# A transformer layer with two top-2 expert FFNs: dense over all eight experts, or gathered by expert

## The chip, the cores and the metric

One Trainium2 chip, all 8 of its cores. Each core runs the same program on its own 4096 of the 32768 tokens; the cores exchange nothing. A core has TensorE (PE, with its weight loads as PEld), VectorE (DVE), ScalarE (ACT), GpSimd (POOL) and SyncE (SP, which here only issues DMAs). The metric is the device time of the slowest core in microseconds.

## The reference

```python
x = x + 0.5 * ffn(layernorm(x), gate_w, expert_w)
x = x + attn(layernorm(x), Wq, bq, Wk, bk, Wv, bv, Wo, bo)
x = x + 0.5 * ffn(layernorm(x), gate_w, expert_w)

def ffn(x):          # 8 experts, each one 1024x1024 matrix
    w, sel = top_k(x @ gate_w.T, 2);  w = softmax(w)
    return sum over the two chosen e of  w_e * (x @ expert_w[e].T)
def attn(x):         # 16 heads of 64, no token looks at another
    q, k = exp(-0.5*(x@Wq+bq)**2), exp(-0.5*(x@Wk+bk)**2)
    return (sum(q*k, per head) * (x@Wv+bv)) @ Wo + bo
```

The model width is 1024 and everything is given in float32; the kernels compute the matmuls in bf16. Both FFNs share the gate and the expert matrices.

## The kernel before, in words

The residual lies transposed in SBUF: a tile is 256 tokens, as 8 chunks of 128 model rows by 256 columns (`XT`, float32). A core works through 16 tiles, in 8 pairs; one tile of a pair is stream A, the other stream B, each with its own PSUM banks and buffers. All eight expert matrices stay in SBUF in bf16 (`Wexp`, 16.8 MB); the attention matrices do not fit beside them, and are read again for every tile from a bf16 copy in DRAM (`w_attn_bf`) in 16 blocks through a ring of 4 (`Wab`).

The FFN is dense. For every expert e, POOL multiplies the normalised tile by that expert's weight of each token (line 649, zero for six of the eight experts), and PE multiplies the product with the expert's matrix (line 297): 8 experts x 8 chunks x 8 output chunks = 512 matmuls with 256 moving columns for one tile and one FFN, all summed in four PSUM banks. DVE adds the banks to `XT` (line 462). The attention (lines 325 to 366) makes q, k, v and the output in 8 pieces each, also with 256 moving columns.

`run(heavy, chain)` sets the order of the work: every engine walks the same list of steps, in which the long stage of one stream (an FFN, an attention) is interleaved with the layernorm and gate of the other. Within an engine the order is fixed. The start stands ahead of all of that: the experts are loaded and cast by POOL's queue (line 627), the attention weights are cast and written back to DRAM (lines 632 and 687), and only then the first tile is loaded (line 665).

## Time and profile before

| | us |
|---|---|
| median of 3 runs | 3060.96 (3059.22 to 3061.32) |
| the profiled execution | 3058.9 |
| its span, slowest core | 3057.2 |
| the other cores | 3048.9 to 3056.8 |

A row of groups reads: line, engine, operation, output <- inputs, shapes, count, busy time in us and mean ns of one, then how long the engine had been idle ahead of these instructions and for whom. The mean ns of a matmul is longer than its share of the pipeline, since neighbours overlap; busy time divided by the count is the pace. In a row of windows the numbers in brackets are counts of instructions.

### The profile page before, as it was taken

Reading aid. Unit: us, or ns where it says so; the run is one execution under the profiler, and the core shown is the slowest. Engines: PE = TensorE matmul, PEld = TensorE weight load, DVE = VectorE, ACT = ScalarE, POOL = GpSimd, SP = SyncE. Lnnn points to the kernel's source line nnn. Section 1 sums busy time; section 2 is a strip of 40 time slices with the busy share of each in tenths; the row PEclk is TensorE's granted clock in tenths of the full one; section 3 lists DMA queues with packets and bytes.
Section 4 is the critical chain, followed back from the end, with each engine's and each line's share of the span. In section 5 each row is a group of like instructions: output and inputs, shape, how many; then the busy total and the mean of one; then the engine's idle time right before and its main releaser. Section 6 shows DMA issues by size and latency. Waiting matters only on the chain.

```text
span 3057.2 us, 57685 instructions; the slowest of 8 cores (3048.9 to 3057.2 us)
## 1 busy us (share of the span) xinstructions
PE 2619.8 (86%) x22240; PEld 2073.5 (68%) x22240; DVE 892.0 (29%) x1920; ACT 526.0 (17%) x1201; POOL 1196.4 (39%) x1059
## 2 busy tenths in 40 slices
PE   0029979998899979998899978999799988999799
PEld 0018757786678857787578856887577865778568
DVE  0012342214421352224422143122522244221530
ACT  0011231103211131112211031111211123110310
POOL 1015215560356405552155603553055512555045
PEclk9999999999999999999999999999999999999999
DMA  9960230104101050103201041011401032010500
GB/s 154 190 166 1 84 111 29 56 1 136 58 29 56 29 163 4 68 17 102 92 29 56 1 157 37 29 56 56 139 20 65 2 111 84 29 43 1 173 22 29
DMA packets 48313, 205.18 MB, mean 67 GB/s; under 512 B 6040, under 2 KB 6040, under 8 KB 42928
## 3 DMA queue, kind: packets, MB, share of 16 engines
q1 hardware_dynamic: 43920, 176.20, 17.0%
q0 software_dynamic: 4128, 25.30, 5.3%
q8 instruction: 185, 3.03, 0.4%
q14 instruction: 80, 0.66, 0.1%
HBM read 201.61 MB, written 25.17 MB: 74 GB/s over the span
## 4 chain that ended last, share of the span: by engine, by line
PE 72%; DVE 11%; another core or an unknown queue 4%; issue 3%; ACT 3%; DMA 3%; DVEq 2%; POOL 1%; ACTq 0%; SPq 0%; POOLq 0%
PE P L297 56%; PE P L349 4%; DVE yecB L412 2%; PE P L325 2%; PE P L366 2%; PE P L331 2%; PE P L233 2%; DVE yecA L412 1%; PE P L225 1%; DVE SAB L414 1%; DMA Wab<-w_attn 1%; PE P L277 1%; POOL yecA L649 1%; DMA w_attn_bf<-Wab 1%
## 5 line engine op out<-in xcount | busy, mean ns | idle before, releaser
L649 POOL TENSOR_TENSOR yecA<-SAA,SCA 128x512 bf16<-128x512 bf16 x512 | 589.8, 1156 | 1302.3 <-ACT SCA L587 874.3
L297 PE MATMUL P<-yecA,Wexp 128*128 128x256 bf16 x8192 | 934.6, 273 | 3.0 <-ACT SCA L587 1.9
L297 PE MATMUL P<-yecB,Wexp 128*128 128x256 bf16 x8192 | 921.1, 273 | 0.0
L297 PEld LDWEIGHTS P<-yecA,Wexp 128*128 128x128 bf16 x8192 | 784.6, 98 | 134.5 <-issue 43.6
L297 PEld LDWEIGHTS P<-yecB,Wexp 128*128 128x128 bf16 x8192 | 790.2, 98 | 118.0 <-issue 27.4
L649 POOL TENSOR_TENSOR yecB<-SAB,SCB 128x512 bf16<-128x512 bf16 x512 | 590.9, 1158 | 386.9 <-PE P L297 386.9
L462 DVE TENSOR_TENSOR XT<-XT,P 128x512 f32<-128x512 f32 x128 | 79.4, 682 | 692.2 <-PE P L297 692.2
L225 PE MATMUL P<-SAA,onescol 128*1 128x256 bf16 x192 | 25.8, 278 | 203.3 <-DVE SAA L385 202.8
L225 PEld LDWEIGHTS P<-SAA,onescol 128*1 128x1 bf16 x192 | 14.5, 84 | 212.8 <-issue 208.9
L325 PE MATMUL P<-SAB,Wab 128*128 128x256 bf16 x512 | 77.6, 302 | 52.1 <-DVE SAB L414 35.2
L536 ACT ACTIVATE yecA<-SAA 128x512 bf16<-128x512 bf16 x96 | 60.4, 629 | 325.8 <-PE P L233 184.4
L412 DVE TENSOR_TENSOR yecA<-SAA,mrbbA 128x512 bf16<-128x512 bf16 x96 | 78.9, 822 | 104.1 <-ACT mrbbA L561 96.2
L325 PEld LDWEIGHTS P<-SAB,Wab 128*128 128x128 bf16 x512 | 51.0, 107 | 75.3 <-issue 65.0
L412 DVE TENSOR_TENSOR yecB<-SAB,mrbbB 128x512 bf16<-128x512 bf16 x96 | 81.0, 844 | 60.1 <-ACT mrbbB L561 54.2
L396 DVE TENSOR_SCALAR MsbA<-P 1x256 f32<-1x256 f32 x24 | 9.8, 409 | 299.7 <-PE P L233 299.7
L536 ACT ACTIVATE yecB<-SAB 128x512 bf16<-128x512 bf16 x96 | 60.4, 629 | 157.8 <-PE P L233 154.8
L499 DVE SCALAR_TENSOR_TENSOR XT<-P,Bias,XT 128x256 f32<-128x256 f32 x128 | 61.2, 483 | 81.5 <-PE P L366 80.0
L349 PE MATMUL P<-SAB,Wab 128*128 128x256 bf16 x512 | 84.7, 321 | 0.2
L587 ACT CAST SCB<-P 128x256 bf16<-128x256 f32 x128 | 47.7, 372 | 195.2 <-PE P L277 186.8
L325 PE MATMUL P<-SAA,Wab 128*128 128x256 bf16 x512 | 66.3, 272 | 17.2 <-ACT yecA L603 10.3
L366 PE MATMUL P<-SCA,Wab 128*128 128x256 bf16 x512 | 60.3, 272 | 23.8 <-DVE XT L499 12.9
L396 DVE TENSOR_SCALAR MsbB<-P 1x256 f32<-1x256 f32 x24 | 9.8, 409 | 239.3 <-PE P L233 239.3
(129 smaller groups left out, 1961.9 us busy)
## 6 DMA issues: line engine op xcount, KB each, us to landing
Wab<-w_attn_bf SPq DMA_DIRECT2D x256, 512.0 KB, 4.2
Wexp<-w_exp POOLq DMA_DIRECT2D x8, 2048.0 KB, 49.2
XT<-x_in SPq DMA_DIRECT2D x16, 1024.0 KB, 6.1
x_out<-XT SPq DMA_DIRECT2D x16, 1024.0 KB, 4.0
Wab<-w_attn POOLq DMA_DIRECT2D x16, 512.0 KB, 11.5
w_attn_bf<-Wab SPq DMA_DIRECT2D x16, 512.0 KB, 9.1
id<-c_id POOLq DMA_DIRECT2D x1, 32.0 KB, 2.1
IND<-c_ind POOLq DMA_DIRECT2D x1, 32.0 KB, 2.6
```

Source lines behind the costliest of these rows:

```text
L225: pe.matmul(B3[0:1, 0:T], onescol[:, :], sa[:, c * T:(c + 1) * T], start=(c == 0), stop=(c == NCH - 1))
L233: pe.matmul(B3[32:33, 0:T], onescol[:, :], yec[:, slot * T:(slot + 1) * T], start=(c == 0), stop=(c == NCH - 1)).then_inc(St.sq_summed, 1)
L297: ins = pe.matmul(St.B[dj % 4][:, lo:lo + T], Wexp[:, ((e * NCH + c) * D + dj * 128):((e * NCH + c) * D + (dj + 1) * 128)], yec[:, (pp * 2 ...
L325: ins = pe.matmul(B0[:, 0:T], lhs(iq, c, dj), sa[:, c * T:(c + 1) * T], start=(c == 0), stop=(c == NCH - 1))
L331: ins = pe.matmul(B1[:, 0:T], lhs(ik, c, dj), sa[:, c * T:(c + 1) * T], start=(c == 0), stop=(c == NCH - 1))
L349: ins = pe.matmul(bank[:, 0:T], lhs(iv, c, dj), sa[:, c * T:(c + 1) * T], start=(c == 0), stop=(c == NCH - 1))
L366: ins = pe.matmul(bank[:, 0:T], lhs(io, c, dj), sc[:, c * T:(c + 1) * T], start=(c == 0), stop=(c == NCH - 1))
L412: ve.tensor_sub(yv, sv, St.mrbb[:, :].unsqueeze(1).to_broadcast([128, 2, T]))
L462: ve.tensor_tensor(xv, xv, St.B[bkid][:, :].rearrange("p (h n) -> p h n", h=2), ALU.add).then_inc(St.ffn_added, 1)
L499: ve.scalar_tensor_tensor(xt[:, dj * T:(dj + 1) * T], bank[:, 0:T], Bias[:, 24 + dj:25 + dj], xt[:, dj * T:(dj + 1) * T], ALU.add, ALU.add ...
L536: se.activation(yec[:, pp * 2 * T:(pp + 1) * 2 * T], sa[:, 2 * cp * T:(2 * cp + 2) * T], ACT.Square).then_inc(St.squared, 1)
L649: gp.tensor_mul(yec[:, pp * 2 * T:(pp + 1) * 2 * T].rearrange("p (h n) -> p h n", h=2), sa[:, 2 * cp * T:(2 * cp + 2) * T].rearrange("p (h ...
```

## The change

The program is written anew. The residual now lies with tokens on partitions, in 32 tiles of 128 tokens (float32, in a ring or in `x1buf`).

The FFNs compute only the two chosen experts of each token. DVE finds the two experts, PE counts by matmuls with a triangular matrix which place each token takes in its expert's list, and POOL writes the token numbers into lists in DRAM by indirect DMAs (`SC`, 8 for every 512 tokens). A list is cut into blocks of 128 rows. There are 39 blocks for each list: the first of each expert, and 31 whose expert is known only when the kernel runs and reaches PE through a register (`block_mms`). A block is gathered by an indirect DMA (`GA`, `GB`), transposed by PE (8 transposes), copied by ACT or DVE, and multiplied with one expert's matrix: 16 matmuls, stationary the tokens, moving 512 columns of weights. Unused rows of a block are padding.

The first FFN has two lists, one for each half of the tokens (2 x 39 = 78 blocks), so that it can begin on the first half while the second is still being normalised. Its results are written to DRAM in bf16 by block (`yrow`), and gathered back by token (`YG`, two gathers for a tile of 128), weighted and added by DVE (`CO`).

The attention works on 8 groups of 512 tokens: 256 matmuls with 512 moving columns for a group, in four PSUM banks in turn; its weights stay in SBUF. They take the place of the experts 3 to 7, whose bf16 copy is put into DRAM during the attention (`DD`, from the float32 input) and loaded back at its end (`EL`). They are loaded when the last block of the first FFN is done (`WA`). The layernorm and combination of the next group and the layernorm and gate of the last one lie between its matmuls, in slots that `schedule()` writes out.

The last FFN makes two passes of 39 blocks, one over the tokens' first experts, one over their second. ACT scales a block's rows by the weights and POOL adds them into `x_out` by an indirect DMA that adds (`SA`, 128 rows of 4 KB, float32). Between the two passes POOL waits until the adds of the first have landed. The attention wrote `x_out` first (`X2`).

```diff
-NT = 16
-T = 256
...
+NBLK = 39
+NDYN = 31
+CB1 = 16
+CB2 = 32
+NPOR = 64
+YS1 = 3
+YS2 = 6
+NGR = 5
...
+def ffn1_order():
+    seq = [(0, i) for i in range(5)]
+    seq += [(1, 0), (1, 1), (1, 2), (1, 3), (1, 4), (0, 5), (1, 5), (0, 6), (1, 6), (0, 7), (1, 7)]
+    seq += [(0, i) for i in range(8, NBLK)]
+    seq += [(1, i) for i in range(8, NBLK)]
+    return seq
...
+def schedule():
...
+    at = {11: 0, 12: 1, 14: 2, 17: 3}
+    for k in range(18):
+        if k < 16:
+            o.append(("ST", 2 * k))
+        if 1 <= k <= 16:
+            o.append(("NM", 1, k - 1))
+            o.append(("AP", 1, 2 * k - 2))
+            o.append(("AP", 1, 2 * k - 1))
+        if k < 16:
+            o.append(("ST", 2 * k + 1))
+            o.append(("LE", 1, k))
+        if 1 <= k <= 16:
+            for t in (2 * k + 2, 2 * k + 3):
+                if t < NT:
+                    o.append(("XL", t))
+        if k >= 3 and k % 2 == 1:
+            u = (k - 3) // 2
+            o.append(("RK", u))
+            o.append(("R3", u))
+            o.append(("SC", u))
+        portions(3)
+        if 1 <= k <= 16:
+            o.append(("T", 1, 2 * k - 2))
+            o.append(("T", 1, 2 * k - 1))
+            o.append(("G", 2 * k - 2))
+            o.append(("G", 2 * k - 1))
+        if k >= 2 and k % 2 == 0:
+            o.append(("R1", (k - 2) // 2))
+        if k == 9 or k == 17:
+            g = 0 if k == 9 else 1
+            o.append(("C1", g))
+            o.append(("C2", g))
+            o.append(("C3", g))
+            o.append(("C4", g))
+            o.append(("C5", g))
+            started[0] = g + 1
+            if g == 0:
+                gather(4)
...
+    n = 4
+    while n < N1:
+        gather(n + 4)
+        if n + 1 < N1:
+            o.append(("TB", n + 1))
+        o.append(("MM", n))
+        portions(1)
...
+        for j in range(8):
+            o.append(("Q", s, j))
+            o += ch.get(f"q{j}", [])
+        for j in range(8):
+            o.append(("K", s, j))
+            if j >= 2:
+                o.append(("BD", s, j - 2))
+            o += ch.get(f"k{j}", [])
+        o.append(("KE", s))
+        for j in range(8):
+            o.append(("V", s, j))
+            if j < 2:
+                o.append(("BD", s, 6 + j))
+            o += ch.get(f"v{j}", [])
+        for j in range(8):
+            o.append(("O", s, j))
+            o += ch.get(f"o{j}", [])
...
+    gathered2 = 0
+    for n in range(N2):
+        while gathered2 < min(n + 5, N2):
+            o.append(("GB", gathered2))
+            gathered2 += 1
+        if n == 0:
+            o.append(("UB", 0))
+        if n + 1 < N2:
+            o.append(("UB", n + 1))
+        o.append(("NN", n))
...
+        def do_tb(n):
+            i = PT[("TB", n)]
+            pe.wait_ge(gr_in[n % NGR], 16 * (n // NGR + 1))
+            pt_free(i)
+            transposes(PTb[i % 2], GR[n % NGR]).then_inc(pt_mm, 1)
...
+        def block_mms(n, xt, ylist, l, idx, done):
+            out = YP[n % 2]
+            if idx < 8:
+                for c in range(8):
+                    for h in range(2):
+                        ins = pe.matmul(out[:, h * 512:(h + 1) * 512], xt[:, c * 128:(c + 1) * 128],
+                                        Wc[c][:, idx * D + h * 512:idx * D + (h + 1) * 512],
+                                        start=(c == 0), stop=(c == 7))
+            else:
+                first_id = nc.next_id()
+                reg = pe.alloc_register(f"wsel{ylist}_{n}")
+                pe.reg_load(reg, ER[l][0:1, idx - 8:idx - 7])
+                off = pe.snap(reg, donate=True, min_val=0, max_val=7 * D)
+                for c in range(8):
+                    for h in range(2):
+                        ins = pe.matmul(out[:, h * 512:(h + 1) * 512], xt[:, c * 128:(c + 1) * 128],
+                                        Wc[c][:, bass.ds(off + h * 512, 512)],
+                                        start=(c == 0), stop=(c == 7))
+                last_id = nc.next_id()
+                for q in range(first_id, last_id):
+                    try:
+                        pe.free_register(bass.RegisterHandle(f"PE_tmp_{q}", mybir.EngineType.PE))
+                    except ValueError:
+                        pass
+                pe.free_register(reg)
+            ins.then_inc(done, 1)
...
+        def do_q(s, j):
+            u = s * 32 + j
+            if j == 0:
+                pe.wait_ge(pt_evac, PT[("T", 2, 4 * s + 3)] + 1)
+            if s == 0:
+                pe.wait_ge(w_in[j], 16 * 9)
+            unit_free(u)
+            for c in range(8):
+                ins = pe.matmul(unit(u), wq(j, c), XT2[:, c * 512:(c + 1) * 512], start=(c == 0), stop=(c == 7))
+            ins.then_inc(q_mm, 1)
...
+        def do_mm(n):
+            ve.wait_ge(blk_mm, n + 1)
+            if n >= YS1:
+                ve.wait_ge(y_out[n % YS1], 16 * (n // YS1))
+            ve.tensor_copy(YS[n % YS1][:, :], YP[n % 2][:, :]).then_inc(y_evac, 1)
...
+        def do_co(t):
+            xb = x1buf(t)
+            ve.wait_ge(x1_in[t % 8], 16 * (t // 8 + 1))
+            ve.wait_ge(yg_in[t % 2], 32 * (t // 2 + 1))
+            ve.scalar_tensor_tensor(xb, yb(t, 0), WT[:, 2 * t:2 * t + 1], xb, ALU.mult, ALU.add)
+            ve.drain()
+            ve.scalar_tensor_tensor(xb, yb(t, 1), WT[:, 2 * t + 1:2 * t + 2], xb,
+                                    ALU.mult, ALU.add).then_inc(comb, 1)
...
+        def do_tb(n):
+            i = PT[("TB", n)]
+            se.wait_ge(pt_mm, i + 1)
+            if n >= 2:
+                se.wait_ge(blk_mm, n - 1)
+            se.copy(xtb(n), PTb[i % 2][:, :]).then_inc(pt_evac, 1)
...
+        def do_nn(n):
+            l, idx = SEQ2[n]
+            se.wait_ge(blk2_mm, n + 1)
+            if n >= YS2:
+                se.wait_ge(sa_out[n % YS2], 16 * (n // YS2))
+            if n == 0:
+                se.wait_ge(gi_done, 4)
+                for i in range(4, 8):
+                    se.wait_ge(x2_out[i], 16 * 4)
+                for i in range(4):
+                    se.wait_ge(x2_out[i], 16 * 4)
+            se.activation(ys2(n), YP[n % 2][:, :], ACT.Copy,
+                          scale=WS[l][:, idx:idx + 1]).then_inc(y2_evac, 1)
...
+        def do_w(k):
+            e, c = k // 8, k % 8
+            if e >= 1:
+                gp.wait_ge(w_in[c], 16 * e)
+            gp.dma_start(Wc[c][:, e * D:(e + 1) * D], w_exp[e, c, :, :]).then_inc(w_in[c], 16)
...
+        def do_sc(u):
+            r = 0 if u < 8 else 1
+            gp.wait_ge(slots_done, u + 1)
+            if u == 0:
+                gp.wait_ge(list_init, 16 * 10)
+            for i in range(4):
+                for c in range(2):
+                    if r == 0:
+                        k = (u % 4) * 4 + i
+                        src = ENT0[:, k * 8:(k + 1) * 8]
+                        dst = lst[u // 4]
+                    else:
+                        k = i * 2 + c
+                        src = ENT1[u % 2][:, k * 8:(k + 1) * 8]
+                        dst = lst[2 + c]
+                    gp.indirect_dma_start(
+                        dst[:, :].rearrange("r (e w) -> (r e) w", w=8),
+                        bass.IndirectOffsetOnAxis(ap=SL[u % 2][:, 2 * i + c:2 * i + c + 1], axis=0),
+                        src, None).then_inc(scat[u % 2], 16)
...
+        def do_ga(n):
+            l, idx = SEQ1[n]
+            gp.wait_ge(gi_done, l + 1)
+            if n >= NGR:
+                gp.wait_ge(pt_mm, PT[("TB", n - NGR)] + 1)
+            if n == 0:
+                gp.wait_ge(gr_zero, 1)
+            if idx == 0:
+                for i in range(3):
+                    cnt = len([r for r in range((l + 1) * 16) if r % 3 == i])
+                    gp.wait_ge(xn_out[i], 16 * cnt)
+            gp.indirect_dma_start(GR[n % NGR][:, :], None, xn1[l][:, :],
+                                  bass.IndirectOffsetOnAxis(ap=GI[l][:, idx:idx + 1], axis=0),
+                                  bounds_check=top1, oob_is_err=False).then_inc(gr_in[n % NGR], 16)
...
+        def do_yg(t):
+            g = t // 16
+            if t % 16 == 0:
+                gp.wait_ge(yr_done, g + 1)
+                for sm, v in stores_upto(last_of[g]):
+                    gp.wait_ge(sm, v)
+            if t >= 2:
+                gp.wait_ge(comb, t - 1)
+            if t < 2:
+                gp.wait_ge(gi_done, 2)
+            for c in range(2):
+                gp.indirect_dma_start(yb(t, c), None, yrow[g][:, :],
+                                      bass.IndirectOffsetOnAxis(ap=YR[:, 2 * t + c:2 * t + c + 1], axis=0)
+                                      ).then_inc(yg_in[t % 2], 16)
...
+        def do_wa(m):
+            gp.wait_ge(blk_mm, N1)
+            for j in range(8):
+                gp.dma_start(wchunk(m, j), w_attn[m, j, :, :]).then_inc(w_in[j] if m == 0 else wa_in[m - 1], 16)
...
+        def do_sa(n):
+            l, idx = SEQ2[n]
+            gp.wait_ge(y2_evac, n + 1)
+            if n == 0:
+                gp.wait_ge(dummy_init, 16 * YS2)
+                for i in range(8):
+                    gp.wait_ge(x2_out[i], 16 * 4)
+            if n == NBLK:
+                for i in range(YS2):
+                    gp.wait_ge(sa_out[i], 16 * len(range(i, NBLK, YS2)))
+            gp.indirect_dma_start(x_out[:, :],
+                                  bass.IndirectOffsetOnAxis(ap=GI[2 + l][:, idx:idx + 1], axis=0),
+                                  ys2(n), None, compute_op=ALU.add).then_inc(sa_out[n % YS2], 16)
...
+        def do_mm(n):
+            l, idx = SEQ1[n]
+            sy.wait_ge(y_evac, n + 1)
+            sy.dma_start(yrow[l][idx * 128:(idx + 1) * 128, :], YS[n % YS1][:, :]).then_inc(y_out[n % YS1], 16)
...
```

What stands in a row. On PE, around the dense FFN before (`yecA` is the scaled tile of stream A, `Wexp` the experts; the other rows are the layernorm of stream B, put between):

```order
L297 MATMUL P<-yecA,Wexp 128x256 x48
L225 MATMUL P<-SAB,onescol 1x256 x8
L297 MATMUL P<-yecA,Wexp 128x256 x32
L233 MATMUL P<-yecB,onescol 1x256 x2
L297 MATMUL P<-yecA,Wexp 128x256 x16
```

One tile of 256 tokens takes 512 of the L297 rows for each FFN. Now on PE, a block of the first FFN whose expert is known only at run time (`PT<-CBF,GR` are the transposes of the gathered rows, `ER` is the list of experts, `SS` the transposed rows, `Wc` the experts):

```order
L505 MATMUL PT<-CBF,GR 128x128 x8
L595 TENSOR_LOAD ER
L599 REGISTER_ALU x2
L599 MATMUL YP<-Wc,SS 128x512
L599 REGISTER_ALU x3
L599 MATMUL YP<-Wc,SS 128x512
L599 REGISTER_ALU
```

From there a register instruction and a matmul alternate until there are 16 matmuls; the register instructions are new, and 124 of the 156 blocks have them. On POOL before, at the end of the start and the beginning of the FFN (loads, then the scaling):

```order
L623 DMA EXPD<-c_expd 16x1024
L627 DMA Wexp<-w_exp 128x8192 x8
L632 DMA Wab<-w_attn 128x2048 x16
L649 TENSOR_TENSOR yecA<-SAA,SCA 128x512 x32
L649 TENSOR_TENSOR yecB<-SAB,SCB 128x512 x32
```

Now on POOL, in the start where the first list is made (`list<-ENT` are the writes of token numbers, `ZA<-list` the gather of the list, `GR<-xn_0` the gathers of the first blocks' rows):

```order
L1159 DMA Wc<-w_exp 128x1024 x6
L1176 DMA list<-ENT,SL 16512x8 x8
L1159 DMA Wc<-w_exp 128x1024 x3
L1190 DMA ZA<-list,IXC 39x1024
L1205 DMA GR<-xn_0,GI 128x1024 x4
```

The loads of the weights now stand in one queue with the indirect DMAs, and the scaling is gone. And on POOL in the last FFN (gathers five blocks ahead, then the adding write of a block):

```order
L1190 DMA ZA<-list,IXC 39x1024 x2
L1253 DMA GR<-xn,GI 128x1024 x5
L1268 DMA x_out<-QX,GI 4864x1024
L1253 DMA GR<-xn,GI 128x1024
L1268 DMA x_out<-QX,GI 4864x1024
```

Each block brings one gather and one adding write, where before nothing but multiplications stood.

## Rows read from the trace of the kernel before

**Rows 1.** The page: busy time by engine, and the granted clock in 40 slices.
```profile
PE 2619.8 (86%) x22240; PEld 2073.5 (68%) x22240; DVE 892.0 (29%) x1920; ACT 526.0 (17%) x1201; POOL 1196.4 (39%) x1059
...
PEclk9999999999999999999999999999999999999999
```

**Rows 2.** Groups by line, of the page: busy us, mean ns, idle before.
```profile
L649 POOL TENSOR_TENSOR yecA<-SAA,SCA 128x512 bf16<-128x512 bf16 x512 | 589.8, 1156 | 1302.3 <-ACT SCA L587 874.3
...
L297 PE MATMUL P<-yecA,Wexp 128*128 128x256 bf16 x8192 | 934.6, 273 | 3.0 <-ACT SCA L587 1.9
```

**Rows 3.** Timeline of PE: start, us, instruction; the end, and around a gap.
```profile
2994.08 56.06 PE L297 MATMUL P<-yecB,Wexp 128*128 128x256 bf16 x512
...
1456.00 1.86 PE L325 MATMUL P<-SAB,Wab 128*128 128x256 bf16 x8 [4.40 <-DVE SAB L414]
...
1459.18 1.04 PE L325 MATMUL P<-SAB,Wab 128*128 128x256 bf16 x8
```

**Rows 4.** Windows: span; busy of PE, PEld, DVE, ACT, POOL; clock; DMA share; GB/s.
```profile
1391.00:1455.00 64.00, 53.44 (x451) 41.27 (x450) 34.27 (x75) 15.51 (x35) 8.17 (x7) 1.00 0.39 132
1455.00:1510.00 55.00, 42.85 (x309) 28.54 (x310) 27.52 (x74) 19.28 (x45) 4.10 (x4) 0.91 0.34 116
1510.00:1745.60 235.60, 231.24 (x2035) 189.79 (x2033) 50.70 (x93) 31.57 (x73) 136.17 (x119) 1.00 0.08 28
```

**Rows 5.** Windows of the start, the same columns.
```profile
0.00:10.00 10.00, 0.00 (x0) 0.00 (x0) 0.00 (x0) 0.00 (x0) 6.19 (x15) 1.00 0.61 61
...
25.00:50.00 25.00, 0.00 (x0) 0.00 (x0) 0.00 (x0) 0.00 (x0) 1.05 (x2) 1.00 1.02 171
...
125.00:175.00 50.00, 0.00 (x0) 0.00 (x0) 0.00 (x0) 0.00 (x0) 5.22 (x10) 1.00 0.98 199
```

**Rows 6.** Timeline of the start.
```profile
22.91 0.53 POOL L627 DMA_DIRECT2D Wexp<-w_exp  x1 [15.38 <-DMA Wexp<-w_exp]
...
35.69 0.53 POOL L627 DMA_DIRECT2D Wexp<-w_exp  x1 [12.24 <-DMA Wexp<-w_exp]
...
188.16 4.20 SPq L680 DMA_DIRECT2D Wab<-w_attn_bf  x4
...
220.26 6.89 PE L297 MATMUL P<-yecA,Wexp 128*128 128x256 bf16 x48 [1.91 <-ACT SCA L587]
```

**Rows 7.** The page: DMA queues, and issues with median us to landing.
```profile
q1 hardware_dynamic: 43920, 176.20, 17.0%
...
Wab<-w_attn_bf SPq DMA_DIRECT2D x256, 512.0 KB, 4.2
...
XT<-x_in SPq DMA_DIRECT2D x16, 1024.0 KB, 6.1
...
Wab<-w_attn POOLq DMA_DIRECT2D x16, 512.0 KB, 11.5
```

**Rows 8.** Groups by line, of the whole trace: copies and small instructions.
```profile
L524 ACT CAST SAA<-XT 128x1024 bf16<-128x1024 f32 x16 | 16.7, 1046 | 112.8 <-DVE XT L462 111.3 <-issue 1.5
...
L385 DVE CAST SAA<-XT 128x1024 bf16<-128x1024 f32 x24 | 20.0, 835 | 197.8 <-DMA XT<-x_in 195.7
...
L462 DVE TENSOR_TENSOR XT<-XT,P 128x512 f32<-128x512 f32 x128 | 79.4, 682 | 692.2 <-PE P L297 692.2
...
L587 ACT CAST SCA<-P 128x256 bf16<-128x256 f32 x128 | 47.6, 372 | 145.0 <-PE P L277 136.2 <-issue 0.5
```

**Rows 9.** Line 260, two transposes with 128 columns loaded: durations min/median/max.
```profile
L260 PEld LDWEIGHTS P<-id,CfA x32: 90/94/146, 211.9 to 2916.0; 8*128 8x128 bf16 x32
```

**Rows 10.** Timeline: a pair of transposes each, and the small chain of one gate.
```profile
1544.40 0.20 PE L260 MATMUL P<-id,CfB 8*128 8x8 bf16 x2
...
1549.88 0.28 PE L268 MATMUL P<-id,wtmB 128*8 128x128 bf16 x2
...
213.54 0.17 DVE L438 TENSOR_SCALAR D2A<-M8A 128x2 f32<-128x2 f32 x1 [0.42 <-ACT M8A L580]
...
213.78 0.17 DVE L440 RECIPROCAL RRA<-D2A 128x2 f32<-128x2 f32 x1
```

**Rows 11.** Windows right behind the gap, the columns of rows 4.
```profile
1456.00:1458.50 2.50, 2.50 (x12) 1.72 (x13) 0.00 (x0) 0.47 (x1) 0.00 (x0) 0.50 0.00 0
...
1459.00:1461.00 2.00, 2.00 (x19) 1.56 (x17) 0.84 (x3) 0.42 (x1) 0.00 (x0) 1.00 0.00 0
```

1665 lines of the change are left out of this document (1017 added, 648 removed).

## Prediction

> **What bounds the kernel now.** I read the page first. PE is busy for 86% of the span, POOL for 39%, and the granted clock is at its upper level in nearly every slice [rows 1]. The groups by line then say what PE does: line 297, the dense experts, has 8192 matmuls in 934.6 us for stream A and as many for stream B, a pace of 114 ns, with hardly any idle time ahead of them; POOL's scaling has 512 instructions of 1.16 us for each stream, and waits more than it works [rows 2]. The timeline shows the floor of that pace: 512 matmuls of 256 columns in 56.06 us, 109.5 ns each [rows 3]. So the FFNs are bound by the columns that PE streams. The windows of one pair of tiles show the rest [rows 4]: of 354.6 us, 119 are attention, where PE is busy 81% of the time (96.3 us), and 235.6 are FFN, at 98%. Eight pairs make 2837 us. Ahead of them stand 200 us in which PE does nothing: the DMA engines are full (share 0.95 to 1.02) and write 170 GB/s in bf16, which is 340 GB/s of float32 read [rows 5]; one load of an expert (4.2 MB read) leaves every 12.6 us or so [rows 6]; the tile loads are issued behind the cast of the attention weights, and the first dense matmul starts at 220 us [rows 6].
>
> **The change part by part.** Removed: 16384 matmuls of 109.5 ns, 1794 us, and all scaling on POOL. Added: 2 x 78 blocks of 16 matmuls of 512 columns. A matmul of 512 columns is not in the trace; I take twice the one of 256, 219 ns, 3.50 us for a block. Transposes: a pair with a 128-column load takes 0.20 us and a pair with 128 moving columns 0.28 us, of which most is the latency of one (mean load 98 ns overlapped); the pace lies between 28 and 107 ns, and I take 55, half of 256 columns [rows 2, 9, 10]. Eight are 0.45 us, a block 3.95 us of PE. The real rows are 64 blocks' worth in each FFN, so 14 of 78 blocks (18%) are padding.
>
> *Start, to the fifth block.* Its DMA: experts 33.5 MB, tokens 16.8 MB, normalised rows written 8.4 MB, lists and spare rows set up 6.3 MB: 65 MB, at 340 GB/s 191 us. The other candidate is the loop itself: a load of a tile waits until the one four tiles earlier is normalised, so a step of two tiles costs a load's landing (6.1 us for 1 MB), statistics (two of about 0.7 us), a copy of 1.05 us on ACT and small things, some 9 us, 16 steps, 145 us [rows 7, 8]. The DMA is later. Added on it: twice the chain from the last place in a list to the first gathered block. It is some 18 small DVE instructions at 0.24 us from start to start [rows 10], 4.5 us, then the writes' landing, the list's gather and the rows' gather, three landings of 4.2 us at least, each with weight loads ahead of it in POOL's queue: 20 us. In the first chain POOL waits for the landing of its list writes, and the weight loads of the next steps and the first gathers are queued behind that wait, so the DMA engines run dry; DVE waits for the list, with the next tiles' statistics behind it. The second chain comes behind the last tile. 231 us (200 if all overlaps, 270 if the loads queue up).
>
> *First FFN.* 74 blocks remain: 292 us. ACT's copy (1.05 us), DVE's (about 1.3 us: 0.68 for 512 columns out of PSUM [rows 8]) and the DMAs of a block (gather and write, 512 KB) lie under 3.95 us. DMA price: queue 1 took 17.0% of 16 engines' 3057 us for 43920 packets, 0.189 us each, mostly of 4 KB [rows 7]. The gathered and the written rows are 2 KB: 0.095 to 0.189 us, 8 per engine and DMA, so 1.5 to 3.0 us for both. Hidden.
>
> *Attention.* 256 matmuls of 219 ns, 56.1 us for 512 tokens; head sums (8 of 512 columns) 1.8; 64 transposes 3.5; gate and ranks 1.5: 63 us, the floor. The ceiling is 119 us, what 512 tokens cost now [rows 4]; there PE waits for ACT and DVE with two banks, and here there are four, one use of each being one ACT or DVE instruction of 0.7 us in 1.75 us. Between them stand layernorms, gates and lists, on which PE waits in order; I take 68, near the floor. Eight groups 544 us. The first group waits for its weights, which are asked for only when the last block is done: q, k and v are 12.6 MB, 37 us, with 3 MB of gathers beside it 46, a landing of 4 on top; PE has work for 30. 20 us. DMA in a group moves 11 MB, 33 us: hidden.
>
> *Between attention and last FFN.* Nothing covers this: statistics and normalising of the last four tiles 8, transposes and gate 3, expert choice and ranks 25 small instructions 6, eight list writes 0.53 us each and a landing 9, two tables of 4.5 us of which one is covered 5, list gathers 5, block gather and transposes 6: 42 us.
>
> *Last FFN.* PE has 3.95 us again. But a block now has an adding write of 512 KB. Its rows, 8 per engine, cost 1.5 us if adding were free; if the destination is read as well as written I count two packets of 0.189 us for a row, 3.0 us. With the gather (0.76 to 1.5) that is 2.3 to 4.5 us. The trace has no adding write and no indirect DMA, so that is open upward: one write at a time with the landing of 11.5 us that a loaded queue showed would be 11.5 us a block [rows 7]. I take 4.5: 351 us. POOL issues two DMAs a block, at 0.53 us like its plain ones [rows 6]; an indirect one may cost more, and bounds from 2.2 us on. Between the passes POOL waits until the adds of the first have landed, with the next gathers queued behind it; five gathered blocks and six result buffers cover most, and at the end the last write is waited for: 13 us for both.
>
> Sum: 231 + 292 + 544 + 20 + 42 + 351 + 13 = 1493 us, and 1.7 outside the span (3058.9 against 3057.2): 1495 us. The profiled execution was 0.07% below the median of the runs, 1 us here, which I leave out. Beside the kernel before: FFN windows 8 x 235.6 = 1885 become 656, attention 8 x 119 = 952 become 564, the time to the first dense matmul 220 becomes 231, and 42 are new.
>
> **The clock.** In dense stretches, with all eight cores running, the granted clock is 1.00, which is 2.4 GHz [rows 1, 4]. It was 0.50, 1.2 GHz, for the matmuls behind a gap of 4.40 us (8 in 1.86 us against 1.04) and then came back [rows 3, 11]. The blocks leave no such gap unless the adding writes hold PE up.
>
> **The rivals.**
> *The adding writes or POOL bind the last FFN.* At 7 us a block, between 4.5 and the 11.5 of one at a time: + 78 x 2.5 = 195, 1690 us. For it: nothing in the trace shows such a write; it reads, adds and writes, and the next pass must wait for it. Against: six buffers.
> *Denser streams lower the clock.* Should matmuls of 512 columns on all cores be granted 0.8, a block takes 4.9 us and a group of the attention 14.5 us more: 70 + 116 + 34 in the last FFN, 1715 us. Against it: 1.00 in the dense windows; the one lower window, 0.91, has gaps in it [rows 4].
> The Trainium skill, "TensorE: Matmul & The Clock Gate", section "Seeing it yourself", states such a rule: a die goes to 13/16 of the clock once three of its cores run dense matmuls. By that rule the kernel before would not show 1.00 either; this case's trace does not agree with it so far.
> *PE's register instructions.* 124 blocks begin with a load from SBUF and five register instructions. PE's sequencer runs ahead, but a block waits for the bank used two blocks earlier, which comes free about 1.3 us into the block before it [rows 8]: 2 us of cover. If they take 1 us more than that, 90 us: 1585 us.
> *All overlaps.* Attention at its floor of 63 (-40), last FFN at PE's 3.95 (-43), start at 205 (-26): 1386 us.
> *Slower than before.* One mechanism, the adding writes of the last FFN, one row after another on each engine. It decides from (3059 - 1495)/78 + 4.5 = 24.6 us a block, 3 us a row at 8 rows per engine; the slowest landing of a whole 512 KB DMA above was 11.5 us. Then over 3061 us. Hardly likely.
>
> **How the numbers follow.** Forecast 0.45; adding writes or POOL 0.20; lower clock 0.10; registers 0.05; all overlaps 0.18; slower 0.02. The likeliest is 1495 us. The range, 1380 to 1700 us, takes in the bounds of start, attention and the block's DMA, and reaches to the rivals on both sides; some 0.18 is left out. A change of 0.2% (6 us) is about what a measurement tells from none. Faster by more: 0.97; within: 0.01; slower: 0.02, which is the last rival.
>
> **What would show it.** Windows of the first FFN: PE above 95% busy, 3.95 us a block; 5 us with gaps that no engine released would be the register rival. The start: the fifth block near 231 us, the DMA share near 1 until then. Attention: 68 us a group, one wait of about 20 us for the attention weights. The last FFN: 4.5 us a block, with the DMA share near 1, and ACT waiting for the adding writes; PE waiting less than 0.6 us a block. 0.8 in PEclk in dense slices would be the clock. The forecast is wrong if the last FFN takes over 6 us a block or a group of attention over 75 us.

## The result, and the profile after

The changed kernel takes 1640.21 us (median of 10 runs, 1604.84 to 1735.7) against 3060.32 of the kernel before. The ratio is 0.527 (95% interval 0.525 to 0.529), which is 1612 us: it leaves out runs in which the cores of one die fell behind at a lower granted clock (0.81 to 0.82 in the one of 1735.7 us), which happens with both kernels and lifts the median, and stretches are compared below on cores of a die that kept its pace, called undisturbed cores. The forecast was 1495 us. The time lies inside the range of 1380 to 1700, but 117 us above the forecast. That gap is what this section and the experiments are about.

The cores of the profiled execution (span, granted clock of TensorE):

```profile
core 3: 1666.4 us, clock 0.924
core 4: 1583.8 us, clock 0.933
core 5: 1592.9 us, clock 0.936
...
core 7: 1582.9 us, clock 0.933
```

From here on, rows of the changed kernel are of core 5. Its windows, cut where the forecast had its steps (window, length, busy of PE, PEld, DVE, ACT and POOL, clock, DMA share, GB/s; compare [rows 4, 5]):

```profile
0.00:286.00 286.00, 72.69 (x666) 48.57 (x666) 88.71 (x360) 83.90 (x111) 112.15 (x148) 0.89 0.76 182
286.00:591.00 305.00, 293.93 (x1792) 151.03 (x1792) 110.01 (x113) 82.69 (x85) 88.49 (x82) 0.99 0.40 128
591.00:1210.60 619.60, 525.53 (x2818) 243.03 (x2818) 341.42 (x690) 250.13 (x367) 222.58 (x212) 0.94 0.50 125
1210.60:1257.80 47.20, 8.62 (x91) 6.95 (x92) 17.37 (x78) 9.71 (x13) 14.40 (x15) 0.54 0.56 182
1257.80:1592.90 335.10, 311.68 (x1858) 157.26 (x1856) 53.27 (x77) 86.92 (x78) 200.59 (x152) 0.98 0.95 171
```

| stretch | forecast | core 5 | difference |
|---|---|---|---|
| start, to the fifth block | 231 | 286 | +55 |
| first FFN, 74 blocks | 292 | 305 | +13 |
| attention, with the wait for its weights | 564 | 620 | +56 |
| between attention and last FFN | 42 | 47 | +5 |
| last FFN, pass wait, last write | 364 | 335 | -29 |
| sum | 1493 | 1593 | +100 |

The other 17 us are the slowest core: in the runs behind the ratio it lay at 1603 to 1622 us, 10 to 29 above this core. The forecast had one number for all cores; in the profiled execution of the kernel before, they lay within 9 us of each other.

Two stretches carry the miss, start and attention; one term was too dear. The places in the trace are these. The steady blocks of the first FFN (timeline: start, us, instruction):

```profile
332.42 0.61 PE L505 MATMUL PT<-CBF,GR 128*128 128x128 bf16 x8
332.87 3.62 PE L599 MATMUL YP<-Wc,SS 128*128 x16
336.32 0.61 PE L505 MATMUL PT<-CBF,GR 128*128 128x128 bf16 x8
```

A block comes every 3.90 us, 0.45 for eight transposes (about 55 ns each) and 3.45 for sixteen matmuls (216 ns each). Line 599 takes the expert's address from a register, line 589 has it fixed, and both run at this pace.

The start. The set-up writes of lists and spare rows and the load of the output bias stand in SyncE's queue ahead of the fifth tile's load, and VectorE's first statistics of that tile wait 44 us:

```profile
10.55 11.07 SPq L1379 DMA_DIRECT2D x_out<-XT  x6
...
30.87 5.68 SPq L1315 DMA_DIRECT2D QX<-x_in  x2
...
60.36 0.69 DVE L741 BATCH_NORM_STATS2 BST<-QX 128x6 f32<-128x512 f32 x1 [44.03 <-DMA QX<-x_in]
```

Later TensorE stands twice at the transpose of a list that is on its way, with blocks and transposes queued behind it:

```profile
171.63 0.30 PE L579 MATMUL G<-CF,ZA 39*128 39x39 f32 x1 [16.46 <-DMA ZA<-list,IXC]
...
278.23 0.30 PE L579 MATMUL G<-CF,ZA 39*128 39x39 f32 x1 [20.96 <-DMA ZA<-list,IXC]
```

Attention. Full groups (first Q matmul to the next group's) take 72.7 to 77.7 us, the last 67.6. The last one has no next group to prepare. TensorE in a full group:

```profile
868.11 0.38 PE L675 MATMUL G<-GR,CBF 128*128 128x512 bf16 x1 [3.42 <-DVE SS L948]
...
897.71 6.52 PE L697 MATMUL YP<-Wc,SS 128*128 128x512 bf16 x16 [4.42 <-DVE SS L955]
```

and the same place one group earlier:

```profile
823.75 3.61 PE L697 MATMUL YP<-Wc,SS 128*128 128x512 bf16 x16 [4.01 <-DVE SS L955]
```

VectorE (the group of 868.11):

```profile
856.02 1.29 DVE L931 SCALAR_TENSOR_TENSOR QX<-ZA,WT,QX 128x1024 f32<-128x1024 bf16 x1 [6.40 <-DMA QX<-x_in]
...
861.15 0.42 DVE L942 TENSOR_TENSOR GR<-GR,SS 128x512 bf16<-128x512 bf16 x1
...
894.08 0.69 DVE L741 BATCH_NORM_STATS2 BST<-QX 128x6 f32<-128x512 f32 x1
...
896.71 0.75 DVE L955 SCALAR_TENSOR_TENSOR SS<-YP,Bias,SS 128x512 bf16<-128x512 f32 x1 [0.16 <-issue]
```

VectorE waits for a tile of the next group (L931), works off both tiles' sums, and only then adds for K (L942). In V it has weighted sums and statistics (L741) ahead of the last scalings (L955), so O starts 4.4 us late. The 16 matmuls behind that stop take 6.52 us instead of 3.61: the clock had fallen to its lower level, as behind the gap of [rows 3, 11]. Not every such stop has that price: behind the one of 4.01 us the matmuls run at full pace, and that group is the shortest full one of the core, 72.7 us.

The last FFN is the contrary case: busy, and cheaper than thought (windows, columns as above):

```profile
1310.00:1360.00 50.00, 48.92 (x297) 25.02 (x296) 8.99 (x13) 14.10 (x13) 32.17 (x25) 1.00 1.04 183
1360.00:1410.00 50.00, 48.01 (x292) 24.52 (x291) 8.30 (x12) 13.37 (x12) 32.17 (x25) 1.00 1.00 167
```

### The profile page after: what moved, and what is told of

Read it like the earlier page. It is cut to its first block, busy times and chain, and to the rows that moved or that the text cites. A ratio compares the mean times of both kernels' runs of the same rounds, so it can differ in the third digit from the quotient of the medians.

```text
span 1666.4 us, 25170 instructions; the slowest of 8 cores (1582.9 to 1666.4 us)
## 1 busy us (share of the span) xinstructions
PE 1225.8 (74%) x7222; PEld 609.2 (37%) x7222; DVE 611.3 (37%) x1317; ACT 513.6 (31%) x653; POOL 637.9 (38%) x607
## 4 chain that ended last, share of the span: by engine, by line
PE 44%; DMA 11%; issue 11%; DVE 10%; POOL 6%; DVEq 5%; another core or an unknown queue 5%; ACT 4%; SPq 2%; ACTq 1%; POOLq 0%
PE YP L599 17%; PE YP L697 8%; PE YP L589 6%; PE YP L664 5%; PE PT L505 4%; DMA GR<-xn,GI 4%; DMA QX<-x_in 4%; POOL x_out L1268 3%; DVE SS L955 2%; DVEq L743 2%; DVE BST L741 2%; DMA Wc<-w_attn 2%; DVEq L932 2%; PE YP L654 1%
## 5 line engine op out<-in xcount | busy, mean ns | idle before, releaser
L599 PE MATMUL YP<-Wc,SS 128*128 x1984 | 455.0, 381 | 13.2 <-issue 6.9
L1176 POOL DMA_INDIRECT list<-ENT,SL x128 | 132.0, 1031 | 390.1 <-DVE SL L846 337.0
L599 PEld LDWEIGHTS YP<-Wc,SS 128*128 128x128 bf16 x1984 | 191.1, 98 | 225.7 <-issue 27.5
L505 PE MATMUL PT<-CBF,ZR 128*128 128x128 bf16 x768 | 72.7, 251 | 145.5 <-ACT ZR L1042 114.7
L925 DVE CAST YS<-YP 128x1024 bf16<-128x1024 f32 x78 | 95.5, 1225 | 228.5 <-PE YP L599 153.1
L697 PE MATMUL YP<-Wc,SS 128*128 128x512 bf16 x512 | 136.1, 425 | 50.0 <-DVE SS L955 50.0
L1205 POOL DMA_INDIRECT GR<-xn,GI x78 | 80.4, 1031 | 168.0 <-PE PT L505 146.1
L664 PE MATMUL YP<-XT,Wc 128*128 128x512 bf16 x512 | 130.6, 404 | 14.3 <-DMA Wc<-w_attn 14.3
L589 PE MATMUL YP<-Wc,SS 128*128 128x512 bf16 x512 | 125.2, 401 | 8.6 <-issue 8.4
L654 PE MATMUL YP<-XT,Wc 128*128 128x512 bf16 x512 | 118.2, 385 | 10.3 <-DMA Wc<-w_attn 9.3
L1268 POOL DMA_INDIRECT x_out<-QX,GI x52 | 83.1, 1598 | 86.6 <-ACT QX L1116 41.7
L505 PE MATMUL PT<-CBF,GR 128*128 128x128 bf16 x1248 | 98.4, 224 | 24.1 <-DMA GR<-xn,GI 22.3
L684 PE MATMUL YP<-XT,Wc 128*128 128x512 bf16 x512 | 114.5, 379 | 0.0
L505 PEld LDWEIGHTS PT<-CBF,GR 128*128 128x128 bf16 x1248 | 83.9, 100 | 62.1 <-issue 31.7
L697 PEld LDWEIGHTS YP<-Wc,SS 128*128 128x128 bf16 x512 | 52.9, 107 | 120.8 <-issue 80.4
L1253 POOL DMA_INDIRECT GR<-xn,GI x78 | 80.9, 1038 | 24.5 <-issue 24.2
```

The costliest lines, as they stand in the source:

```text
L505: ins = pe.transpose(bank[:, c * 128:(c + 1) * 128], rows[:, c * 128:(c + 1) * 128], idb)
L589: ins = pe.matmul(out[:, h * 512:(h + 1) * 512], xt[:, c * 128:(c + 1) * 128], Wc[c][:, idx * D + h * 512:idx * D + (h + 1) * 512], start= ...
L599: ins = pe.matmul(out[:, h * 512:(h + 1) * 512], xt[:, c * 128:(c + 1) * 128], Wc[c][:, bass.ds(off + h * 512, 512)], start=(c == 0), stop ...
L654: ins = pe.matmul(unit(u), wq(j, c), XT2[:, c * 512:(c + 1) * 512], start=(c == 0), stop=(c == 7))
L664: ins = pe.matmul(unit(u), w[:, c * 128:(c + 1) * 128], XT2[:, c * 512:(c + 1) * 512], start=(c == 0), stop=(c == 7))
L684: ins = pe.matmul(unit(u), w[:, c * 128:(c + 1) * 128], XT2[:, c * 512:(c + 1) * 512], start=(c == 0), stop=(c == 7))
```

## The experiments

"The first FFN ends" is the end of its last matmul, and a group's length is from its first Q matmul to the next group's. The edits are shortened; `...` stands for what is left out, and where an experiment builds on an earlier one, its edit is against that one.

**Late initialisation.** Only the lists that the first FFN needs are written ahead of the tile loads; the others, the spare rows and the bias are written inside the first FFN.

```
-        for i in range(4): ... lst[i] <- INI
-        for r0 in range(NTOK, NTOK + NSPARE, 128): x_out[r0:r0 + 128] <- INI
+        init_list(0, list_init); init_list(1, list_init)
+        if 18 <= n < 27: o.append(("IN", n - 18))      # the rest, one a block
```

> Edit: the writes that set up the lists of the last FFN, the spare rows of x_out and the load of the output bias (together 5.8 MB) are issued inside the first FFN instead of ahead of the fifth tile's load. In the changed kernel SyncE issued that load at 30.9 us and it landed at 60 us, with DVE idle for 44 us. Theory A (the start is held up by this queue): the first statistics after the fourth tile start near 25 us instead of 60, and the fifth block of the first FFN starts 30 to 35 us earlier than 286 us, near 253; the kernel takes about 1580 us. Theory B (the start is bound by the bytes of the experts, 191 us of DMA): the stall goes, but the later steps get slower by as much, since expert loads take the place; the fifth block moves by under 10 us, and the time stays near 1610 us.

Measured: 1620 us (median of 4, 1595 to 1661). The fifth block starts at 250 and 258 us on cores 5 and 7, against 286 and 275; the first FFN ends at 555 and 563, against 591 and 580; all behind it is as before, and the cores of die 1 have spans of 1553 to 1571 (1583 to 1593). The 1580 us expected for the slowest core were not reached: the shortest run took 1595. The waits of VectorE for tiles in the start (us in total, times, longest), of the changed kernel and of this one:

```profile
DVE BST L741 <- DMA QX<-x_in: 91.1, 17, 44.0
```
```profile
DVE BST L744 <- DMA QX<-x_in: 54.8, 13, 14.6
```

The wait of 44 us is gone (the longest is now 15), and the total is 36 us less, the same as the fifth block on this core gained. The place in SyncE's queue, and with it 17 to 36 us, is shown.

**No second load of x.** From the third group on, the tiles are not loaded again (what is in the buffer is used, so the residual path is wrong there).

```
-            sy.dma_start(x1buf(t), x_in[...]).then_inc(x1_in[t % 8], 16)
+            if s < 2: sy.dma_start(x1buf(t), x_in[...]).then_inc(x1_in[t % 8], 16)
```

> Edit: from the third group of the attention on, the tiles of x are not loaded again; the combination adds to what lies in the buffer, as soon as it has been stored and normalised (so part of the residual is missing from the result). All instructions stay but 24 loads of 512 KB. Theory A (a group takes 75 us instead of the 62 of PE's work because DVE stands at the combination until the load has landed, and the sums of q and k queue behind it): the stretches where DVE waits 6 us for a load go, and a group takes 68 to 71 us, the span about 30 us less. Theory B (DVE's own work in the slots, not the wait, makes q and k late): a group stays within 1.5 us of 75.

Measured: full groups of 75.1, 75.1, 73.2, 74.2, 74.6 and 73.0 us on core 5, a mean of 74.2 against 75.3. That is 1 us a group, the result of theory B. The long idle time at L931 is a wait of an engine that would be early anyway; taking it away gains next to nothing.

**Plain writes instead of adding ones** in the last FFN (so the attention part is overwritten).

```
-                                  ys2(n), None, compute_op=ALU.add)
+                                  ys2(n), None)
```

> Edit: the indirect writes of the last FFN overwrite the rows of x_out instead of adding to them (the result then lacks what the attention wrote). Theory A (an adding write costs the DMA engines two passes of its bytes, 3.0 us a block, and they bind the last FFN at 4.2 us a block): the DMA share in the last FFN falls from 1.0 to about 0.6 to 0.7 and a block takes 3.9 us, so the last FFN is 15 to 25 us shorter. Theory B (adding is free for the engines, the scattered 4 KB rows are what fills them): the share stays at 0.9 or more, and the last FFN is as long as before.

Measured: first to last matmul of the last FFN 305.3 us on core 5, 304.9 on core 7, against 324.1 and 324.2, so 3.91 us a block instead of 4.15. The windows show where the adding was paid, and that it was paid beside TensorE:

```profile
1300.00:1350.00 50.00, 50.00 (x307) 25.68 (x306) 8.87 (x13) 13.93 (x13) 25.82 (x26) 1.00 0.56 189
1350.00:1400.00 50.00, 50.00 (x310) 25.77 (x308) 8.98 (x13) 14.51 (x13) 25.68 (x26) 1.00 0.53 181
```

The DMA share is 0.53 to 0.56 where it was 1.00 to 1.04, at about the same GB/s (181 to 189, and 167 to 183): with adding writes the engines are held twice as long, for 4.2 us of a block instead of 2.1. This costs only 19 us in all, which fits: 4.2 us is hardly more than TensorE's 3.90.

**Two weight portions a step instead of three** in the start, more in the first FFN.

```
-        portions(3)            # start, each pair of tiles
+        portions(2)
-        portions(1)            # first FFN, each block
+        portions(3)
```

> Edit: two instead of three pieces of the experts are issued with each step of the first 18; the rest (experts 5 to 7) is issued with the first blocks of the first FFN, three pieces a block. Theory A (each step waits for its tiles' loads, and these wait behind the pieces of the experts in the same DMA engines): the steps get shorter by about 1.5 us each and the fifth block comes 15 to 25 us earlier than 286 us; blocks 10 to 15 wait a few us in all for experts 5 to 7. Theory B (the steps are bound by the chain of statistics, normalising and list writes, or by the setup writes at the beginning): the fifth block moves by under 5 us.

Measured: the fifth block at 267 us on core 5 (286) and 275 on core 7 (275); the first FFN ends at 583 (591) and 592 (580). On core 7 TensorE waits 14.5 us for gathered rows in the first FFN instead of 9.1, and for weights besides. What left the start came back in the FFN: nothing is gained on core 7, and 8 of 19 us are left on core 5.

**VectorE's weighted sums cut to 8 columns**, waits unchanged.

```
+            w = D if t < 4 else 8
-            ve.scalar_tensor_tensor(xb, yb(t, 0), WT[...], xb, ALU.mult, ALU.add)
+            ve.scalar_tensor_tensor(xb[:, 0:w], yb(t, 0)[:, 0:w], WT[...], xb[:, 0:w], ...)
```

> Leaves out most of the weighted sum of a token's two expert rows: for tiles 4 to 31 the two VectorE instructions of 1.28 us each act on 8 of 1024 columns. All waits stay. Per full group of attention VectorE then works 4.9 us less (of 45). Theory A, VectorE is late at the scalings of K's and V's stage because these sums and the statistics stand ahead of them in its queue: TensorE's stop of 4.4 us between V and O and most of the 3.4 us stop at the first block-diagonal product go, the half clock behind the V stop goes too, and a full group takes 68 to 71 us instead of 75 to 76; the group at the end, which has none of this work for a next group, stays at 66 to 67; a core of die 1 ends 35 to 45 us earlier. Theory B, the excess over 68 is the chain ScalarE square, VectorE sum, ScalarE exponential, TensorE product, or TensorE's clock: groups stay within 1 us of 75.

Measured: groups of 69.0, 69.3, 69.9, 69.2, 69.4 and 70.1 us on core 2, and 68.4 to 69.1 on core 3; on cores 0 and 1 they are less even, 68.5 to 74.1. The stop between V and O, and the matmuls behind it:

```profile
870.21 3.61 PE L697 MATMUL YP<-Wc,SS 128*128 128x512 bf16 x16 [1.12 <-DVE SS L957]
```

It is 1.12 us instead of 4.42, and the matmuls behind it run at full pace (3.61 instead of 6.52). The stop of about 3 us in K stayed (2.88), contrary to what was expected. The expectation had half of what was cut: there are eight sums a group, 10.3 us, which became 1.8. VectorE's busy time still fell by only 6 us a group, from 45 to 39, since in each group one small instruction had become long beside an addition on GpSimd:

```profile
874.54 2.37 DVE L765 SCALAR_TENSOR_TENSOR NR<-MV,RS 128x2 f32<-128x2 f32 x1
```
```profile
874.47 2.41 POOL L1232 TENSOR_TENSOR QX<-QX,BO 128x1024 f32<-128x1024 f32 x1
```

The same instruction takes 0.15 us elsewhere. So the sums cost 6 us of a group's time though VectorE works for only 45 of 75 us, and the additions on GpSimd are a first sign of what the next experiments ran into.

**Another order in attention.** If order is the matter, it can be had without leaving anything out.

```
-            put("k1", ("R1", u)); put("k4", ("RK", u)); put("v0", ("R3", u), ("SC", u))
+            put("o2", ("R1", u)); put("o4", ("RK", u)); put("o5", ("R3", u))   # SC: next q1
-            put("q7", ("CO", b[1]), ...); put("k0", ("S2", b[0]), ...); put("k3", ("S2", b[1]), ("LE", 2, pb))
+            put("k1", ("CO", b[1]));      put("k3", ("S2", b[0]));      put("k5", ("S2", b[1]), ("LE", 2, pb))
-            put("v5", ("S2", b[2])); put("v7", ("S2", b[3]), ("LE", 2, pb + 1))
+            put("v7", ("S2", b[2])); put("o0", ("S2", b[3]), ("LE", 2, pb + 1))
```

> Same work, another order in attention: the second expert sum of the next group's tiles stands behind K's second scaling instead of ahead of the first, its statistics two slots later; the statistics of the third and fourth tile stand behind the last scaling of V instead of ahead of it; the routing of the previous group's tokens (R1, RK, R3) moves from the stages of K and V to that of O, and its scatters to the next group's Q. Theory A, order: the stop between V and O falls from 4.4 to about 1.5 us and with it the slow matmuls behind it (6.4 us for 16 instead of 3.6), a full group takes 69 to 71 us instead of 75 to 76, and a core of die 1 ends 30 to 40 us earlier than the changed kernel's. Theory B, VectorE's total or the chain from ScalarE decides: at most 2 us a group. Against both: the later transposes of the next group's last tiles hold up the first Q, as a new stop of some us there.

Measured: 1670 us (median of 6). On undisturbed cores the full groups take 72 to 76 us, mostly 75, and the last 65.1; nothing is gained. The stop between V and O is 2.4 to 4.0 us, not 1.5. VectorE and GpSimd on core 1 say why:

```profile
886.17 3.82 DVE L935 SCALAR_TENSOR_TENSOR QX<-ZA,WT,QX 128x1024 f32<-128x1024 bf16 x1
890.06 1.28 DVE L937 SCALAR_TENSOR_TENSOR QX<-ZA,WT,QX 128x1024 f32<-128x1024 bf16 x1
```
```profile
883.70 2.35 POOL L1234 TENSOR_TENSOR QX<-QX,BO 128x1024 f32<-128x1024 f32 x1 [10.77 <-ACT ZR L1046]
...
886.53 2.36 POOL L1234 TENSOR_TENSOR QX<-QX,BO 128x1024 f32<-128x1024 f32 x1
```

A weighted sum that takes 1.28 us took 3.82, and it ends 1.10 us after GpSimd's addition of the bias. With the new order these two lie side by side. In the changed kernel this happens to two sums of 64 on core 5, at 505.91 and 659.08 us (2.35 and 3.02 us), and to none in its full groups, where all take 1.28. A second cause is ScalarE, which waits in its queue for statistics placed one slot ahead (2.75 us), and holds up the next exponential.

**Block tables in two parts.** TensorE's transpose of the second list is put behind the fourth to seventh block, which need only the first list.

```
-        if k == 9 or k == 17: o += C1, C2, C3, C4, C5
+        if k == 17: o += [("C1", 1), ("C2", 1)]; gather(7); o.append(("C3", 1))
+    o += [("TB", 5), ("MM", 4), ("TB", 6), ("MM", 5), ("MM", 6), ("C4", 1), ("C5", 1)]
```

> The table of each half's blocks is made in two parts: the list's gather is issued where it was, but TensorE's transposes of it stand later, for the first list behind a further pair's transposes and gate products, for the second behind the fourth to seventh block, which use only the first list (order of blocks 0 to 6 of the first half, then 0 to 6 of the second). Theory A, TensorE stands 16 us (first list) and 21 us (second) because the wait is in its queue ahead of work that is ready: the end of the first FFN comes 15 to 20 us earlier on a core of die 1 (586 to 566..571 on core 5), since four blocks of 3.9 us lie in the second wait and little of the first is won. Theory B, the stretch is bound by loads (DMA share 0.75 to 0.95) or GpSimd's queue: the end of the first FFN moves by less than 5 us.

Measured: 1653 us (median of 4); the first FFN ends at 583 to 593 us on undisturbed cores 0 to 3 (580 to 591 in the changed kernel). This is theory B's result, by GpSimd's queue. On core 3 the wait had moved:

```profile
265.16 1.01 PE L506 MATMUL PT<-CBF,GR 128*128 128x128 bf16 x8 [16.52 <-DMA GR<-xn,GI]
...
279.61 0.30 PE L580 MATMUL G<-CF,ZA 39*128 39x39 f32 x1
```
```profile
244.69 1.01 POOL L1177 DMA_INDIRECT list<-ENT,SL  x1 [0.27 <-issue]
...
256.29 1.08 POOL L1206 DMA_INDIRECT GR<-xn,GI  x1 [0.27 <-issue]
```

The list's wait is gone, but the rows of the sixth block are asked for only at 256.29, behind 16 list writes of 1.23 us and the weight portions in GpSimd's queue, and TensorE waits 16.52 us for them.

**Late initialisation, order and tables together.**

> The late initialisation of the first round of runs, the new order in attention and the split of the block tables together. If the three act on different stretches, the cores of die 1 end 25 + 35 + 16 = about 75 us earlier than the changed kernel's (1583 to 1593 there, so about 1510 to 1520), and the time is about 1535. If the start is bound by one thing of which each of the two start edits takes the same part, the sum is 15 to 20 us less. If a theory on the single edit falls, its part is missing here too.

Measured: 1658 us (median of 6), undisturbed cores 1560 to 1580 us. The first FFN ends at 558 to 569 us, as with the late initialisation alone, and groups take 75 us. Two of the three parts gave nothing, as they did alone, so the spans of 1510 to 1520 us that were expected were not reached.

**Order, second try.** The bias additions are put behind O's first slot, ScalarE's pair two slots behind its statistics.

```
-            put("v3", ..., ("BO", b[0])); put("v4", ("BO", b[1]))
+            put("o0", ..., ("BO", b[0]), ("BO", b[1]))
-            put("k5", ("S2", b[1]), ("LE", 2, pb))
+            put("k5", ("S2", b[1])); put("k7", ("LE", 2, pb))
```

> In the first reordering of attention a full group stayed at 75 us, with the stop between V and O at 3.6 us, because GpSimd's bias addition (2.35 us) had come to lie beside VectorE's weighted sum, which then took 3.82 instead of 1.28 us, and because ScalarE waited 2.8 us in K's stage for the statistics of the tile it was to normalise. This order moves the bias additions of the first two tiles from the V stage to O's, the square root's ScalarE pair two slots behind its statistics, the routing's last part to the next group's Q. Theory A, those two waits kept the gain away: full groups of 70 to 72 us on the undisturbed die, no weighted sum over 1.4 us, stop between V and O under 2 us. Theory B, VectorE's queue in the V stage has no room for two weighted sums whatever their place: 74 to 76 us.

Measured: full groups 74.9 to 77.0 us on core 5, last one 64.3, the stop between V and O 3.6 to 3.95 us. The third stop in K fell from 2.36 to 0.86 us, so ScalarE's part holds. The long sums stayed:

```profile
883.88 3.35 DVE L934 SCALAR_TENSOR_TENSOR QX<-ZA,WT,QX 128x1024 f32<-128x1024 bf16 x1
887.31 3.21 DVE L936 SCALAR_TENSOR_TENSOR QX<-ZA,WT,QX 128x1024 f32<-128x1024 bf16 x1
```
```profile
883.80 5.64 POOL L1233 TENSOR_TENSOR QX<-QX,BO 128x1024 f32<-128x1024 f32 x2 [9.26 <-ACT ZR L1045]
```

GpSimd waited for nothing but the normalised tile, and so it ran the additions in the V stage all the same. A slot in the schedule fixes a place in each engine's queue, not a time.

**Tables, second try.** The gathers for the sixth and seventh block ahead of the last list writes.

```
+            if n == 2: gather(7)
-            gather(7)                       # at k == 17
```

> As the first split of the block tables, but the row gathers of the sixth and seventh block are issued before the last 16 scatters of list entries in GpSimd's queue instead of behind them, where TensorE waited 16.5 us for the sixth block's rows. Theory A, GpSimd's queue (16 scatters of 1.23 us and 9 weight portions ahead of those gathers) took back the gain: blocks 4 to 7 follow one another without a stop over 2 us, TensorE's wait for the second list is under 8 us, the wait for the first rows behind it about 6 us, and the first FFN ends at 565 to 575 us on undisturbed cores, 10 to 18 earlier than in the changed kernel. Theory B, the weight loads of experts 5 and 6 or the list itself: the end stays at 580 to 593.

Measured: one run of 1609 us. The first FFN ends at 570, 571, 575 and 576 us on the cores of die 1 (580 to 591 in the changed kernel): 4 to 20 us gained on a core, 13 in the mean, in the one run there is. TensorE now goes on through the wait, with smaller stops of other kinds, two of which are above the 2 us expected (core 5):

```profile
256.23 6.49 PE L590 MATMUL YP<-Wc,SS 128*128 128x512 bf16 x16 [4.38 <-DMA Wc<-w_exp]
262.66 0.30 PE L580 MATMUL G<-CF,ZA 39*128 39x39 f32 x1
270.69 1.86 PE L506 MATMUL PT<-CBF,GR 128*128 128x128 bf16 x16 [7.73 <-DMA GR<-xn,GI]
```

**The new order without GpSimd's additions**, to test what stretched the sums (the first reordering; the bias is added in 8 columns only).

```
+            w = D if t < 4 else 8
-            gp.tensor_tensor(xb, xb, BO[:, :], ALU.add).then_inc(bo_done, 1)
+            gp.tensor_tensor(xb[:, 0:w], xb[:, 0:w], BO[:, 0:w], ALU.add).then_inc(bo_done, 1)
```

> The first reordering of attention, with GpSimd's addition of the output bias cut to 8 of 1024 columns for tiles 4 to 31 (so most of the bias is left out there). If VectorE's long instructions come from GpSimd's additions beside them, the weighted sums that took 3.82 us take 1.28, the two small ones of the routing that took 1.14 and 1.82 us take 0.17, and full groups on undisturbed cores take 71 to 73 us instead of 75. If the long ones come from something else (the scatters' descriptors, DMA), they stay.

Measured: groups of 69.7 to 71.7 us on all four undisturbed cores, where the same order with the additions had 75. VectorE (line, busy us, mean ns, idle before; 764 to 1000 us), of the reordering (core 1) and of this kernel (core 5):

```profile
L935 DVE SCALAR_TENSOR_TENSOR Wc<-ZA,WT,Wc 128x1024 f32<-128x1024 bf16 x8 | 13.6, 1704 | 11.9 <-DMA Wc<-x_in 11.4 <-issue 0.5
L839 DVE TENSOR_TENSOR W<-W,EX 128x4 f32<-128x4 f32 x4 | 7.3, 1818 | 0.4
```
```profile
L935 DVE SCALAR_TENSOR_TENSOR Wc<-ZA,WT,Wc 128x1024 f32<-128x1024 bf16 x8 | 10.2, 1280 | 11.6 <-DMA Wc<-x_in 11.1 <-issue 0.5
...
L839 DVE TENSOR_TENSOR W<-W,EX 128x4 f32<-128x4 f32 x4 | 0.7, 164 | 0.4
```

VectorE's lengthened instructions came from GpSimd's additions, and with them 3.5 us of a group; the stop between V and O is 1.7 to 2.1 us, and no matmuls behind it are slow.

**All that held, with the full result.** The bias goes to TensorE as one more matmul of each product in O.

```
+            pe.matmul(unit(u), ONE, BOR[:, h * 512:(h + 1) * 512], start=True, stop=False)
-                                wchunk(3, c)[:, h * 512:(h + 1) * 512], start=(c == 0), stop=(c == 7))
+                                wchunk(3, c)[:, h * 512:(h + 1) * 512], start=False, stop=(c == 7))
```

> All that held, in one kernel with the full result: late initialisation of the later lists, block tables in two parts with the row gathers ahead of the scatters, the first reordering of attention with ScalarE's pair two slots behind its statistics, and the output bias no longer on GpSimd but as one more matmul of 128x512 in each of the 8 products of the O stage (TensorE 8 x 0.22 = 1.7 us more a group). If the parts act on different stretches: fifth block work and first FFN end at 540 to 550 on undisturbed cores (591 and 580 in the changed kernel, 555 and 563 with the late initialisation alone, 571 and 576 with the tables alone), full groups of attention 71 to 73 us, last FFN as it was (324), spans of undisturbed cores 1510 to 1530, time 1530 to 1560, so 3 to 5% under the changed kernel. If the late initialisation and the tables save the same wait, the first FFN ends at 555 to 560. If VectorE's long weighted sums had another cause than GpSimd's additions, groups stay at 75.

Measured: 1597 us (median of 6, 1569 to 1627); against the kernel before, a ratio of 0.514 (0.510 to 0.518), 2.4% under the changed kernel's 0.527, where 3 to 5% were expected. The cores that kept pace came out as expected or a little better: the first FFN ends at 539, 548, 539 and 549 us on die 0, groups take 69.7 to 71.9 us, spans are:

```profile
core 0: 1511.5 us, clock 0.949
...
core 5: 1625.9 us, clock 0.933
```

core 0 being the shortest of 1512 to 1528 on die 0 (undisturbed cores of the changed kernel have 1583 to 1593), and core 5 the longest. The time of 1530 to 1560 was missed, since the other die had a core of 1567 us or more in every run, also in the three behind the ratio (1569, 1572 and 1589 us). The trace shows where the lagging cores lose time, though not why. Their ScalarE and VectorE stand still for something that nothing in the profile releases (the waits call it remote), such as ScalarE at the same instruction of six groups (core 5; us in total, times, longest):

```profile
ACT SS L1098 <- remote: 54.0, 6, 9.5
```

Such stops come to 128 us of ScalarE and 34 us of VectorE on core 5, and to nothing on cores 0, 1 and 3. The profiled execution of the changed kernel has the same picture, 72 us of ScalarE and 65 us of VectorE on core 3 and none on cores 4 to 7, and the kernel before has no such stop on any core. The cause stays open; no experiment was aimed at it.

## Why the prediction came out 117 us low

The time is inside the range and the ratio near the one forecast, in part by luck: the steps below were 129 us too low together, and one was 29 us too high.

- **Removed work and the pace of a block: right.** 3.95 us was said, 3.90 measured, with twice the 256-column pace for 512 columns and about 55 ns for a transpose (0.45 us for eight). The registers cost nothing.
- **Start, to the fifth block: a failed step, by 55 us.** The forecast had 191 us of full DMA engines and 40 us in which they run dry. The share of 0.76 over 286 us is 217 us of engine time and 69 without, so both were too small. The working counted the bytes of the set-up writes but not their place: ahead of the fifth tile's load in SyncE's queue they stop the ring of four tiles for 44 us, and the late initialisation gives 17 to 36 us back. The two list chains (16.5 and 21.0 us of waiting) were about their 20 us each; they can be partly covered (13 us). What remains with the late initialisation, 19 and 27 us against the sum on cores 5 and 7, was not taken apart further; VectorE still waits 54.8 us in 13 pieces for tiles there.
- **First FFN: 13 us over.** Its blocks are 0.05 us under the forecast; between 488 and 537 us TensorE waits 7.9 us for gathered rows and 2.2 for VectorE's copy, and runs slowly behind some of these stops. There the preparation of the attention's first tiles stands in the same queues: GpSimd waits for a weighted sum, with the row gathers behind it, and later 10.7 and 12.2 us for normalised tiles.

```profile
481.60 0.96 POOL L1220 DMA_INDIRECT ZA<-yrow,YR  x1 [16.50 <-DVE QX L933]
```

- **Attention: the other failed step, and the largest, by 56 us.** "I take 68, near the floor" named the layernorms, gates and lists, but only as something that TensorE might wait for. VectorE was priced at one 0.7 us instruction a unit. It also carries 10.3 us of weighted sums (eight of 1.28) and 6 of statistics for the group ahead, and 6 more for the one behind, in a fixed order with the scalings. Leaving out the sums alone gives 69 us. The last group, with nothing to prepare ahead, took 66 to 68, about what the forecast had for every group. The section on the clock saw no gap to come outside the last FFN, but most full groups have one of 4.0 to 4.4 us with slow matmuls behind it, which cost 1.4 to 2.9 us more. The first group's wait was right: 24 us in pieces, 20 net.
- **Between: near,** 47 for 42, with 17 of them in one wait for a list's gather.
- **Last FFN: too dear by 29 us.** Two passes of an adding write was right in kind: the share doubles. The size was a little high: 4.5 us of DMA a block were forecast, the upper bound of the working, and it took 4.2 in a block of 4.15. ScalarE was to wait for the writes, but it waits only for TensorE's results; what waits is TensorE for gathered rows, 7.3 us in 8 pieces.
- **The rivals.** Adding writes at 7 us, registers, and all overlaps fell with 4.15 us, 3.90 us and the two long stretches. The clock was at 1.00 in the dense windows of the profiled execution, as before, with 512 columns as with 256.
- **What was missing: the spread of the cores.** The slowest core is 10 to 29 us behind a typical one, and no term stood for it. What holds it up is not known; in the profiled executions the lagging cores have the stops without a releaser that the last experiment names.

The forecast's own bound, "a group of attention over 75 us", was reached by four of six full groups (72.7 to 77.7), and it was the right alarm.

## What to carry to other kernels

Once the large matmul work is gone, the sum of busy times says little. An engine that is busy for 60% of a stage (VectorE here) still holds it up when work for the next group stands ahead of what this group needs, and a free-running queue (GpSimd's) can put its work beside exactly the instructions that it stretches. So price a stage by what stands in front of the instruction that ends it, on each engine's queue, set-up DMAs included; and move work between queues only after checking where it will run, since a slot is not a time.

## What the runs showed of the hardware

- **VectorE and GpSimd exclude one another** for some instructions. Beside GpSimd's additions in SBUF (2.35 us each), VectorE's instructions on SBUF took 3.82 us for 1.28, 2.37 for 0.15, and 1.82 on average for 0.16; one that reads PSUM (L959, 0.75 us) kept its time. The lost time shows as a longer VectorE instruction, not as idle time ahead of it. The Trainium skill, "SBUF — State Buffer", section "Who interferes with whom", states it as a lock on a shared pair of ports, for VectorE instructions in a two-port mode or with both inputs in SBUF, and spares those with at most one SBUF input outside such a mode. The runs agree: the sums of 1.28 us have both inputs in SBUF, and L959, with one input in PSUM and one in SBUF, is spared.
- **An adding indirect write** is dear for the DMA engines: a block's gather and adding write hold them about twice as long as its gather and plain write (share 1.00 to 1.04 against 0.53 to 0.56). GpSimd needs 1.55 to 1.60 us for its issue (1.00 for a plain one); a gather takes mostly 0.91 to 1.08 us, with 0.27 us between two.
- **A stop can cost more than its length.** 4.42 us of idle TensorE was followed by 16 matmuls in 6.52 us instead of 3.61, 4.01 us on the same core by none slower, and 1.11 us by none slower. With the sums cut to 8 columns, one of 2.88 us was followed by 8 matmuls in 3.09 us instead of 1.89.
- **A register-addressed weight** costs a block nothing (3.90 us either way).
